# Score matmuls as row-half pairs, a third score bank, copies and adds on other engines, and one stage table per engine

## The edit

Keys are kept once, unpadded, in `kT`. The scores of an even and the following odd head are made together: each contracts over the 64 rows of its head, in two halves of 256 columns, in turns. Scores use three banks (0, 1 and 5) in rotation; layer 0's own rotation has one bank (6) instead of two; chunks rotate over four banks instead of three. `pr` and `pt` get a fourth slot. The copy of the attention output out of PSUM moves from VectorE to ScalarE, the halving adds from VectorE to GpSimd. Every engine gets its own stage table, and several waits of VectorE stand later.

```diff
-PLAN = ((-12, "load"), (-6, "dd"), (1, "loadx"), (2, "tanh"), (4, "lerp"), (7, "lerp2 vr"),
...
+PLAN = {
+    "SP": ((-127, "load"), (0, "vre kwe loadx wsum.0 wsum.1 wsum.3")),
+    "ACT": ((-4, "tanh lerp"), (1, "vre lerp2 kwe ge"), (12, "gqe gke"), (15, "smalle axe.0 axe.1 axe.2 axe.3"),
...
+    "POOL": ((-31, "dd"), (-13, "lerp"), (6, "lerp2"), (9, "kwe kv.0"), (17, "kv.1"), (21, "prod.0"),
...
+    "PE": ((-12, "dd"), (6, "vr"), (10, "kw"), (12, "g"), (16, "gq"), (19, "gk"), (20, "small"), (21, "ax.0"),
...
+    "DVE": ((-1, "lerp"), (13, "ge selq.0 selq.1"), (14, "scan.0"), (17, "gqe"), (19, "smalle"), (22, "se.0"),
...
-        kz = sb("kz", [P, 2, HP, T])
+        kT = sb("kT", [P, HP, T])
-        pr = sb("pr", [P, 3, T])
+        pr = sb("pr", [P, 4, T])
-        pt = sb("pt", [P, 3, NT, P])
+        pt = sb("pt", [P, 4, NT, P])
...
-        RB = Banks(bank[5:7], r_fill, {"act": r_act, "dve": r_dve}, r_units, now, B)
+        RB = Banks(bank[6:7], r_fill, {"act": r_act, "dve": r_dve}, r_units, now, B)
...
-                y_units.append((f"y{k}", "dve", k % 3 if k + 1 < NCHUNK else 0))
+                y_units.append((f"y{k}", "dve", k % 4))
...
-            if s[0] == "att" and k < NATT:
-                y_units.append((f"s{k}", "act", k % 2 if k > 0 else 2))
+            if s[0] == "att" and k < NATT and k % 2 == 0:
+                y_units += [(f"s{a}", "act", (0, 1, 3)[a % 3]) for a in (k, k + 1)]
...
-        YB = Banks([bank[0], bank[1], bank[4]], y_fill, {"act": y_act, "dve": y_dve}, y_units, now, B)
+        YB = Banks([bank[0], bank[1], bank[4], bank[5]], y_fill, {"act": y_act, "dve": y_dve}, y_units, now, B)
...
 # GpSimd, l1_att (moved there from VectorE)
+                        gp.tensor_tensor(yg[:, k], yg[:, k], yg[:, n + k.start:n + k.stop], ALU.add).then_inc(half_add, 1)
...
+                            gp.tensor_tensor(yg[:, 0:n], yg[:, 0:n], yg[:, n:2 * n], ALU.add).then_inc(half_add, 1)
...
 # ScalarE, l1_att (moved there from VectorE)
+                if r == 0 and 0 <= t < NT:
+                    if t > 0:
+                        act.wait_ge(*TB.filled(f"o{t - 1}"))
+                    act.wait_ge(pv_done, at(pv_done) + HP * (t + 1))
+                    act.activation(oo[:, 1, :], OBK[:, :], ACT.Copy).then_inc(o_read, 1)
...
 # TensorE, l1_att
-                if a < NATT:
-                    t, h = a // H, a % H
-                    bk = open_(YB, f"s{a}")
+                if a < NATT and a % 2 == 0:
+                    t, c = a // H, a % H // 2
                     if a == 0:
                         pe.wait_ge(*TB.was_read(f"q{NT - 1}"))
-                    pe.matmul(bk[:, :], qT[:, h // 2, t * P:(t + 1) * P], kz[:, h % 2, h // 2, :], start=True, stop=True)\
-                      .then_inc(y_fill, 1)
+                    banks = [open_(YB, f"s{a + hp}") for hp in range(2)]
+                    for k in range(2):
+                        ks = slice(k * T // 2, (k + 1) * T // 2)
+                        for hp in range(2):
+                            rows = slice(hp * DH, (hp + 1) * DH)
+                            mm = pe.matmul(banks[hp][:, ks], qT[rows, c, t * P:(t + 1) * P], kT[rows, c, ks], start=True, stop=True)
+                            if k == 1:
+                                mm.then_inc(y_fill, 1)
```

More of the change, by code:

```diff
@@ L46 @@
 G_LAG, Q_LAG, S_LAG, K_LAG = 1, 3, 2, 5
-PLAN = ((-12, "load"), (-6, "dd"), (1, "loadx"), (2, "tanh"), (4, "lerp"), (7, "lerp2 vr"),
[10 rows of a table removed]
-        (89, "base x0 oe.3"), (90, "scat join"), (92, "ln"), (94, "xT"), (96, "xTe"), (99, "gates"),
-        (101, "rank.1"), (104, "rank.2 rank.3"), (105, "rank.4 sig"))
+PLAN = {
+    "SP": ((-127, "load"), (0, "vre kwe loadx wsum.0 wsum.1 wsum.3")),
+    "ACT": ((-4, "tanh lerp"), (1, "vre lerp2 kwe ge"), (12, "gqe gke"), (15, "smalle axe.0 axe.1 axe.2 axe.3"),
[14 rows of a table added]
+}
 A_KNOTS = ((0.0, 2.5), (0.438, 56.0), (0.458, 60.0), (1.0, 106.0))
@@ L123, in l0_slots @@
 def l0_slots():
-    early = [(-0.2, ("load",)), (-0.1, ("dd",)), (0.9, ("tanh",)), (1.9, ("lerp",)), (4.1, ("vr",)), (4.6, ("vre",))]
+    early = [(-0.2, ("load",)), (-0.1, ("dd",)), (0.9, ("tanh",)), (1.0, ("lerp",)), (1.1, ("vr",)), (1.2, ("vre",))]
     a = [[("lerp2",)], [("kw",)], [("kwe",)], [("g",)], [("ge",)], [("selq", 0)], [("selq", 1)], [("gq",)], [("gqe",)],
@@ L194, in l1_slots, with body_stages @@
     return out
-def body_stages():
+def body_stages(eng):
     l1 = [s for _, s in l1_slots()]
     at = []
-    for n, names in PLAN:
+    for n, names in PLAN[eng]:
         for name in names.split():
@@ L205, in body_stages @@
             at.append((n, (kind,) + tuple(int(v) for v in k)))
[L206 to L209, removed]
+    out = [(i * len(l1) + n, 1, 0, ("l1", i) + s) for i in range(B) for n, s in enumerate(l1)]
+    out += [(i * len(l1) + n, 0, i, ("l0", i + 1) + s) for i in range(B - 1) for n, s in at]
+    out = [u for *_, u in sorted(out, key=lambda u: u[0:3])]
     place = {u: n for n, u in enumerate(out)}
+    order = {"PE": ((("l1", -1, "chunk", NCHUNK - 1), ("l0", 0, "xT")), (("l0", 0, "gates"), ("l1", 0, "emb"))),
+             "DVE": ((("l1", -1, "state"), ("l0", 0, "ln")), (("l0", 0, "sig"), ("l1", 0, "emb")),
+                     (("l1", -1, "chunk", NCHUNK - 1 + G_LAG), ("l0", 0, "gates"))),
+             "POOL": ((("l0", -1, "base"), ("l0", 0, "dd")),)}
     for b in range(1, B):
[L213 to L218, removed]
+        for old, new in order.get(eng, ()):
+            old, new = (u[0:1] + (b + u[1],) + u[2:] for u in (old, new))
+            assert old[1] == 0 and old[0] == "l0" or place[old] < place[new], (old, new)
     return out
@@ L489, in layers @@
         stage = {}
-        stage["wq"] = kz[:, 0, :, :].rearrange("p b c -> p (b c)").rearrange("p (g c f) -> p g c f", g=G, c=HP)
-        stage["wk"] = kz[:, 1, :, :].rearrange("p b c -> p (b c)").rearrange("p (g c f) -> p g c f", g=G, c=HP)
+        stage["wq"] = kT[:, :, :].rearrange("p b c -> p (b c)").rearrange("p (g c f) -> p g c f", g=G, c=HP)
+        stage["wk"] = qT[:, :, :].rearrange("p b c -> p (b c)").rearrange("p (g c f) -> p g c f", g=G, c=HP)
         stage["wv"] = vv[:, :, :].rearrange("p a b -> p (a b)").rearrange("p (g c f) -> p g c f", g=G, c=HP)
@@ L533, in newton_start @@
                               ALU.mult, ALU.add).then_inc(sem_, 1)
-            eng.wait_ge(sem_, at(sem_) + base + 2)
         def newton_step(eng, y, v, w, n, sem_, base, k):
+            eng.wait_ge(sem_, at(sem_) + base + 3 * k + 2)
             eng.scalar_tensor_tensor(out=w[:, 0:n], in0=y[:, 0:n], scalar=-0.5, in1=y[:, 0:n],
@@ L543, in newton_step @@
                                      op0=ALU.add, op1=ALU.mult).then_inc(sem_, 1)
-            eng.wait_ge(sem_, at(sem_) + base + 3 * k + 5)
         def all_meet(eng):
@@ L565, in run @@
                     f(*s[3:])
-        FIRST, BODY = first_stages(), body_stages()
+        FIRST = first_stages()
         @block.sync
@@ L676, in _ @@
             sp.wait_ge(first_end, 4)
-            run(st, BODY)
+            run(st, body_stages("SP"))
             sp.wait_ge(next_xT, 16 * B)
@@ L707, in p_xT @@
                 gp.wait_ge(ld_xT, 16)
[L710 to L716, removed]
             def l0_dd():
@@ L808, in l1_att @@
                         masked(gp, t, 1, zm_ready)
+                for part in range(3):
+                    t, r = divmod(a - A_LAG[part], H)
+                    if r != 0 or not 0 <= t < NT - 1:
+                        continue
+                    if part < 2:
+                        n = HALF * E * DH
+                        k = slice(part * n // 2, (part + 1) * n // 2)
+                        if part == 0:
+                            gp.wait_ge(zm_ready, at(zm_ready) + 2 * t + 2)
+                        gp.tensor_tensor(yg[:, k], yg[:, k], yg[:, n + k.start:n + k.stop], ALU.add).then_inc(half_add, 1)
+                    else:
+                        for j, n in enumerate((2 * E * DH, E * DH)):
+                            gp.wait_ge(half_add, at(half_add) + 4 * t + 2 + j)
+                            gp.tensor_tensor(yg[:, 0:n], yg[:, 0:n], yg[:, n:2 * n], ALU.add).then_inc(half_add, 1)
             st = {("l0", "dd"): l0_dd, ("l0", "lerp"): l0_lerp, ("l0", "lerp2"): l0_lerp2, ("l0", "kwe"): l0_kwe,
@@ L813, in _ @@
                   ("l1", "chunk"): l1_chunk, ("l1", "att"): l1_att}
-            run({**st, ("p", "xT"): p_xT, ("p", "nulls"): p_nulls}, FIRST)
+            run({**st, ("p", "xT"): p_xT}, FIRST)
             all_meet(gp)
-            run(st, BODY)
+            run(st, body_stages("POOL"))
         @block.scalar
@@ L937, in l1_chunk @@
                         turned = TB.bank(f"{u}{t}")[:, :].rearrange("p (c n) -> p c n", c=HP)
[L938 to L944, removed]
-            def l1_att(a):
+                        copy(f"{u}{t}", TB, (qT if kind == QUERY else kT)[:, :, ts], turned)
+            def l1_att(a):
```

(45 more changed lines are left out.)

## The computation

```python
q5 = (x @ Wq).reshape(b, t, H, E, DH)            # H = 8 heads, E = 5 experts, DH = 64
kv = (x @ Wkv).reshape(b, t, 2, H, E, DH)
k5, v5 = (kv[:, :, 0], kv[:, :, 1])
q = jnp.einsum('bthed,bthe->bhtd', q5, sd_g)     # gates: sigmoid, top 3 of 5 experts
k = jnp.einsum('bthed,bthe->bhtd', k5, ss_g)
v = jnp.einsum('bthed,bthe->bhtd', v5, ss_g)
attn = jax.nn.softmax(jnp.einsum('bhid,bhjd->bhij', q * scale, k), axis=-1)
out = jnp.einsum('bhij,bhjd->bihd', attn, v)
o5 = jnp.einsum('bthd,dm->bthm', out, Wo).reshape(b, t, H, E, DIM)
return jnp.einsum('bthem,bthe->btm', o5, md)
```

## The kernel as it stood

| what | value |
|---|---|
| median of 3 runs | 1723.4 us |
| profiled execution, own time | 1722.44 us |
| its span in the profile | 1720.8 us |
| mean granted TensorE clock | 0.948 |
| TensorE busy | 1547.3 us (90%) |
| VectorE busy | 1184.0 us (69%) |
| GpSimd busy | 821.3 us (48%) |
| ScalarE busy | 562.7 us (33%) |
| halving adds on VectorE (L1718, L1723) | 38.5 + 31.4 us |
| output copies on VectorE (L1703) | 20.9 us |
| chain that ended last | TensorE 77%, VectorE 15%, GpSimd 3% |

### Profiler output for the unedited kernel

How to read it: one execution, slowest core, us unless ns; L and a number is a source line. 1 busy time by engine, 2 the same in 40 slices (tenths; PEclk the granted TensorE clock), 3 DMA queues, 4 the chain that set the end, 5 groups by cost and what they waited for, 6 DMA issues and landing times.

```text
span 1720.8 us, 23133 instructions
## 1 busy us (share of the span) xinstructions
PE 1547.3 (90%) x8562; PEld 969.0 (56%) x8562; DVE 1184.0 (69%) x2074; ACT 562.7 (33%) x1229; POOL 821.3 (48%) x505
## 2 busy tenths in 40 slices
PE   4786799979999799988999799988999799996998
PEld 1464365655566465654666455664656555664555
DVE  6763777677767678576776778576776778666644
ACT  1221213532154312532145311542135321451154
POOL 0332466327752468326653368425663276522622
PEclk9586899999999999999999999999999999998999
DMA  8520311002100201003110021002110021000000
GB/s 287 169 52 23 80 25 56 2 7 74 50 32 1 58 23 50 32 1 80 25 56 2 15 66 49 32 1 80 25 56 1 7 74 50 25 1 7 1 1 7
DMA packets 36063, 72.30 MB, mean 42 GB/s; under 512 B 6017, under 2 KB 19538, under 8 KB 34290
## 3 DMA queue, kind: packets, MB, share of 16 engines
q1 hardware_dynamic: 35954, 70.84, 14.2%
HBM read 59.88 MB, written 10.94 MB: 41 GB/s over the span
## 4 chain that ended last, share of the span: by engine, by line
PE 77%; DVE 15%; POOL 3%; issue 2%; SPq 1%; ACT 1%; DMA 1%; DVEq 0%; ACTq 0%; POOLq 0%
PE bank L1218 22%; PE bank L1252 13%; PE bank L1274 6%; PE bank L1259 6%; PE bank L1232 4%; PE bank L1117 3%; PE bank L1090 2%; PE bank L1175 2%; PE bank L1166 2%; PE bank L1184 2%; PE bank L1124 2%; PE bank L1135 2%; POOL yg L555 1%; PE bank L1300 1%; DVE rk L1617 1%
## 5 line engine op out<-in xcount | busy, mean ns | idle before, releaser
L1218 PE MATMUL bank<-wqkv_s,x2T 128*128 128x512 f32 x960 | 464.6, 606 | 5.6 <-DVE yg L1684 5.6
L1252 PE MATMUL bank<-kz,qT 128*128 128x512 f32 x512 | 280.5, 630 | 43.1 <-ACT pr L958 41.1
L555 POOL TENSOR_TENSOR yg<-oo,wins 128x1280 f32<-128x1280 f32 x56 | 141.3, 2541 | 366.9 <-DVE oo L1732 366.9
L1706 DVE TENSOR_REDUCE nmax<-bank 128x1 f32<-128x512 f32 x256 | 174.8, 685 | 145.2 <-PE bank L1252 142.5
L1684 DVE TENSOR_TENSOR yg<-bank,sg 128x512 f32<-128x512 f32 x336 | 224.8, 684 | 69.8 <-PE bank L1232 38.9
L1218 PEld LDWEIGHTS bank<-wqkv_s,x2T 128*128 128x128 f32 x960 | 171.4, 195 | 150.6 <-issue 123.0
L852 ACT ACTIVATE pt<-bank 128x512 f32<-128x512 f32 x256 | 152.9, 597 | 240.6 <-PE bank L1259 239.3
L958 ACT ACTIVATE pr<-bank,nmax 128x512 f32<-128x512 f32 x256 | 175.2, 684 | 107.4 <-DVE nmax L1706 105.4
L1259 PEld LDWEIGHTS bank<-ident,pr 128*128 128x128 f32 x1024 | 132.5, 146 | 132.2 <-issue 126.3
L795 POOL TENSOR_TENSOR vv<-vv,yg 128x512 f32<-128x512 f32 x88 | 129.4, 1470 | 112.5 <-DVE yg L1684 106.3
L1259 PE MATMUL bank<-ident,pr 128*128 128x128 f32 x1024 | 158.9, 281 | 0.0
(11 more groups left out here) (246 smaller groups left out, 2303.1 us busy)
## 6 DMA issues: line engine op xcount, KB each, us to landing
vb<-v_scratch SPq DMA_DIRECT2D x32, 512.0 KB, 4.5
rb<-r_scratch SPq DMA_DIRECT2D x32, 512.0 KB, 6.4
rb<-pos_scratch SPq DMA_DIRECT2D x8, 1024.0 KB, 4.3
wqkv_s<-in_wqkv_dram SPq DMA_DIRECT2D x1, 3840.0 KB, 11.8
xT_scratch<-ax SPq DMA_DIRECT2D x9, 256.0 KB, 2.1
xTp<-xT_scratch SPq DMA_DIRECT2D x9, 256.0 KB, 10.1
v_scratch<-vb SPq DMA_DIRECT2D x8, 256.0 KB, 2.0
r_scratch<-rb SPq DMA_DIRECT2D x8, 256.0 KB, 2.2
```

What stands on the lines that cost most here:

```text
L555: eng.tensor_tensor(yg[:, :].rearrange("p (h e d) -> p h e d", h=H, e=E)[:, hs], oo[:, 0, :].rearrange("p (h d) -> p h d", h=H)[:, hs].uns ...
L1218: pe.matmul(bk[:, :], x2T[:, t * P:(t + 1) * P], wqkv_s[:, kind, e, :], start=True, stop=True)\
L1252: pe.matmul(bk[:, :], qT[:, h // 2, t * P:(t + 1) * P], kz[:, h % 2, h // 2, :], start=True, stop=True)\
L1706: dve.tensor_reduce(nmax[:, a:a + 1], YB.bank(f"s{a}")[:, :], X, ALU.max, negate=True)\
```

## A guess before measuring

TensorE was taken to bound the kernel in the attention steps. 1723 us less 70 for the paired scores and 20 for the batch ends gave about 1635 us, with 1575 to 1695 us in 8 of 10 cases.

## On the chip

The edit saved 5.2% of the run time.

The changed kernel takes 1633.38 us (median of 4 runs, 1627.11 to 1637.02) against 1722.4 us before (4 runs, 1720.68 to 1725.57). The ratio is 0.9477, with a 95% interval of 0.9443 to 0.9512: 89 us, or 5.2%, faster.

The account below looks back on a forecast made before the run.

Parts of the forecast that it names:

- the paired scores: Attention steps: two 64-row scores side by side, 0.4 to 0.7 us won per pair of heads, 70 us taken as gained.
- the batch ends: Batch ends: adds and copies leaving VectorE and an own order per engine bring 2 to 3 us per batch, 20 us.
- A pair saves 0.8 us, about 100 us in all: Scores on TensorE: if row halves overlap like column halves, each of 128 pairs of heads saves 0.8 us, about 100 us.
- a column pair of 1.08 us: L1166 in the trace before: two 512-column matmuls in 1.08 us, about 0.95 net, taken as nearest to a row pair.
- a ring of scores, transposes, copy and exponential: Attention steps, three banks: the second score waits for the exponential three heads back, a ring of 3.1 to 3.4 us.
- The way it might have ended slower: Scores: half-row matmuls don't overlap, ring longer by 0.2 us per pair, about 1745 us; chance of slower 0.08.

## Afterwards

### Why the prediction held, and where its terms were off

**The total.** The forecast was 1635 us (1575 to 1695), from 70 us for the paired scores and 20 us for the batch ends. Measured were 1633.38 us. That the sum came out within 2 us was luck, as errors of opposite sign met: the stretch from the first batch's layer 1 to the last one's (seven batch periods) became 111.3 us shorter and the last batch 3.4, more than the 90 forecast, and the start, for which the forecast had nothing, became 23.4 us longer.

**Main cause.** The two 64-row scores of a pair run side by side in TensorE. The time from the start of the scores to the start of what follows, idle time left out, fell from 239 to 136 us over the whole kernel. With the pairs alone undone (each score one 512-column matmul over 128 rows, which leaves out the separation of two heads, everything else as changed) the kernel took 1694.16 us, so 61 of the 89 us were gone. The pairs pay only together with the rest: the kernel before with the pairs and nothing else, on two score banks, took 1911.9 us, 187 us slower, and TensorE waited 212.8 us for exponentials there, which still held the banks.

**The rest of the gain.** TensorE's idle time in the seven periods fell from 94.8 to 59.9 us. Of these 35 us the copies and adds moved off VectorE explain 12 (71.6 us of idle time with them put back alone); the others go to the own tables, banks and slots together, which no run took apart. What it cost to undo the pairs alone and the moved work alone, 61 and 33 us, makes 94 of the 115 us that were gained behind the start.

**"A pair saves 0.8 us, about 100 us in all", estimated from a column pair of 1.08 us.** Right in size: two scores now take 1.07 us instead of 1.83 (0.86 and, behind a product with the values, 0.97), and the total fell by 103 us. The column pair itself was read a little short, as 0.95 us net; the trace has 1.01 until the next operation (877.53 to 878.54 us). And with the pairs alone undone the scores took 225.7 us in all: 89 of the 103 us are the overlap, and 13 come from the two scores now standing together, none directly behind a product with the values. The Trainium skill has it in "TensorE: Matmul & The Clock Gate", section "Why this matters for your kernels", that matmuls of few rows on distinct row groups run concurrently. The trace agrees, with the records of a pair starting two by two, 5 to 6 ns apart. Two 256-column matmuls of one half and then two of the other took the same time as the alternating ones (1631.04 us). A 64-row matmul is not cheaper by itself: eight records on one half held TensorE 1.08 us where eight of 128 rows held it 0.98.

**"A third of it is lost to a ring of scores, transposes, copy and exponential, 3.1 to 3.4 us long."** The size was about right (70 us were forecast, 61 measured), the reason was not. Without layer 0's work a pair takes 3.26 us, but TensorE has no gap in it: 1.07 for scores, 0.58, 1.03 and 0.58 for transposes, values and transposes, while ScalarE idles about 0.35 us before each copy. With three banks TensorE itself stays the limit. A piece of the loss is that the transposes became longer, 0.58 us where they took 0.43 and 0.53; with the pairs alone undone they took 117.1 us in the seven periods instead of 125.5. The transposes now stand twice per pair between matmuls of another array shape; before, only the value products had another shape. In "TensorEngine Tiling (Array Packing)", section "Key Properties", the Trainium skill has it that changing the tiling mode drains TensorE. By that, four changes per pair of heads instead of two would explain it, which is an argument and not shown; the trace agrees, with about 0.10 us per change before (0.97 - 0.86 and 0.53 - 0.43) and 0.13 after (1.07 + 0.58 + 0.58, less 0.86 + 0.43 + 0.43, is 0.51 for four). No run changed the number of these changes alone. Another 8 us of the loss are idle time, 59.9 us in the seven periods with the pairs and 52.1 without.

**"Batch ends and moved work bring 20 us."** This is the term that was mis-sized, as a sum of independent parts. With the output copies and halving adds alone put back on VectorE the kernel took 1666.42 us, 33 us more: TensorE then waits for the last add at the batch ends (18.1 us in 7 waits), and over the 10 us behind each of them its granted clock is 0.50 or 0.51. With one shared table instead of one per engine it took 1846.75 us, 213 us more. Part of that is what the banks took, since the third score bank was layer 0's second one (53 us of waits at the matmuls of layer 0 for its only bank); the rest was not taken apart.

**What was left out: the price of that bank at the start.** The prediction didn't mention layer 0's rotation. In the first batch layer 0 has no layer 1 beside it, and with one bank TensorE works in pieces (17.66 us busy from 100 to 120 us, at a granted clock of 0.59) instead of in one at 0.93. With two banks for the first batch alone the kernel took 1606.05 us, 27 us less than the changed one. So the seven periods and the last batch gained 115 us, and the start gave 23 us back. Not all of this is fixed by the bank: the start on one bank took 205.6 us at a clock of 0.674, but 192.3 at 0.745 in the profiled execution with the copies and adds back on VectorE, which has the same start. Why the clock differed stays open.

**The way it might have ended slower** was named as half rows that don't overlap, at 1745 us. They overlap. (Its own terms, 1723 and 0.2 us for each of 128 pairs, give 1749 us, or 1729 with the 20 us of the batch ends.) The real danger lay in the rest of the change: the pairs on two banks with nothing else changed, and the single layer-0 bank without the own tables, are both slower than the kernel before by over 120 us.

### What to carry to other kernels

When matmuls are made cheaper by issuing two at once, count the PSUM banks first. With two score banks a pair could open only when both had been read, and the pairs alone made the kernel 187 us slower; together with a third bank, own tables, fourth slots and moved work it became 89 us faster. A bank taken from another rotation has a price where that rotation stands alone; look at the start and at the last batch separately, since a bank that is idle there can be lent (27 us here). Moving small operations off an engine can be worth more than the waits it ends: here 12 us of waiting went with 34 us of the periods, as the clock was lower behind the waits. It was still less than the 91 us that these operations are busy.

### What the runs showed of the hardware

- The records of 64-row matmuls of 256 columns on opposite row halves start 5 to 13 ns apart and overlap whether or not the halves alternate in the program; a couple of records starts every 215 ns, and a 512-column record over 128 rows every 430 ns (886.20 and 886.63 us).
- On one half alone, eight 64-row records of 128 columns hold TensorE 1.08 us, eight of 128 rows 0.98.
- The first couple of records of such a pair holds TensorE about 0.32 us instead of 0.215, and transposes behind it or behind the value products hold it 0.58 instead of 0.43 us.
- The time moves by more than the idle time does where the granted clock moves with it: in the start of the kernel 2 us of additional waiting came with 25 us of additional time (clock 0.775 with two banks, 0.674 with one), and with copies and adds back on VectorE 11.7 us of waiting came with 34.2 us in seven periods (0.987 and 0.963). With the same program in the start the clock was 0.745 in one execution and 0.674 in another, 192.3 and 205.6 us.
